# A feed-forward stage moved inside its branches, with its edge corrections on another engine

**Profile.** The page is one execution under the profiler, slowest core; times in us unless marked ns, Lnnn a source line. Parts: engine busy times, 40 slices in busy tenths (PEclk is TensorE's granted clock), DMA queues, the critical chain, the costliest instruction groups (busy, mean ns, idle before and its releaser), DMA issues.

```text
span 443.3 us, 14226 instructions
## 1 busy us (share of the span) xinstructions
PE 410.0 (92%) x5918; PEld 278.1 (63%) x5918; DVE 382.6 (86%) x615; ACT 311.0 (70%) x360; POOL 82.9 (19%) x119
## 2 busy tenths in 40 slices
PE   1999997799999999999999999999999987899976
PEld 1666674466657766666666676676666744576764
DVE  4789999978978879879879879879879898999995
ACT  2466677457788866766767667666756687999985
POOL 2266554930000120010120010101001010212110
PEclk9999999899999999999999999999999996999999
DMA  7702000611211211111111111211101000000102
GB/s 225 210 1 73 1 1 16 212 39 37 74 37 38 71 33 46 62 38 50 61 38 50 61 38 41 71 37 39 50 25 50 4 0 4 0 26 26 49 24 72
DMA packets 27587, 22.52 MB, mean 51 GB/s; under 512 B 7232, under 2 KB 27268, under 8 KB 27524
## 3 DMA queue, kind: packets, MB, share of 16 engines
q1 hardware_dynamic: 26112, 21.59, 15.2%
q10 hardware_dynamic: 1412, 0.01, 0.2%
HBM read 6.91 MB, written 2.10 MB: 20 GB/s over the span
## 4 chain that ended last, share of the span: by engine, by line
PE 48%; DVE 29%; ACT 13%; issue 5%; DMA 3%; ACTq 0%; SPq 0%; POOL 0%; DVEq 0%; POOLq 0%
DVE arena L718 17%; PE sc L1626 10%; PE heads L1643 5%; ACT arena L1265 5%; PE heads L1644 4%; PE heads L1645 4%; PE heads L1452 4%; PE sc L1463 3%; PE sc L1732 3%; ACT qq L1343 2%; PE by L1531 2%; DMA kst<-kk 2%; ACT qq L1351 2%; PE bx L1463 2%; PE by L1463 2%
## 5 line engine op out<-in xcount | busy, mean ns | idle before, releaser
L1265 ACT ACTIVATE arena<-sc,kb 128x1024 f32<-128x1024 f32 x160 | 169.9, 1113 | 78.1 <-PE sc L1626 78.1
L718 DVE SCALAR_TENSOR_TENSOR arena<-arena 128x1024 bf16<-128x1024 f32 x160 | 191.9, 1230 | 33.5 <-ACT arena L1265 33.5
L1643 PEld LDWEIGHTS heads<-v,arena 128*128 128x128 bf16 x1280 | 117.6, 97 | 41.5 <-issue 27.6
L1643 PE MATMUL heads<-v,arena 128*128 128x65 f16 x1280 | 131.9, 194 | 4.7 <-DVE arena L718 2.7
L1644 PE MATMUL heads<-v,arena 128*128 128x64 f16 x1280 | 130.9, 195 | 0.0
L1645 PE MATMUL heads<-v,arena 128*128 128x65 f16 x1280 | 130.3, 193 | 0.0
L1626 PE MATMUL sc<-qs,kst 64*128 64x512 f16 x960 | 118.5, 379 | 3.7 <-DVE kk L660 1.6
L1644 PEld LDWEIGHTS heads<-v,arena 128*128 128x128 bf16 x1280 | 119.4, 98 | 0.1
L1645 PEld LDWEIGHTS heads<-v,arena 128*128 128x128 bf16 x1280 | 119.4, 99 | 0.0
L1626 PEld LDWEIGHTS sc<-qs,kst 64*128 64x128 f16 x960 | 40.1, 94 | 49.7 <-issue 5.1
L496 POOL TENSOR_TENSOR ss<-ss,halves 128x16 f32<-128x16 f32 (+1 forms) x10 | 27.4, 2740 | 24.6 <-DVE ss L638 24.6
(11 more groups left out here) (213 smaller groups left out, 599.6 us busy)
## 6 DMA issues: line engine op xcount, KB each, us to landing
kst<-kk SPq DMA_DIRECT2D x80, 128.0 KB, 2.0
xs<-in_x SPq DMA_DIRECT2D x8, 256.0 KB, 5.1
qs<-qq SPq DMA_DIRECT2D x16, 128.0 KB, 2.0
out<-cbuf SPq DMA_DIRECT2D x7, 256.0 KB, 2.1
xs<-in_ctx SPq DMA_DIRECT2D x6, 256.0 KB, 5.9
xs<-in_L_ffn_w SPq DMA_DIRECT2D x1, 1024.0 KB, 6.3
cbuf<-in_L_ffn_w SPq DMA_DIRECT2D x1, 1024.0 KB, 8.3
arena<-in_L_xattn_W_kv SPq DMA_DIRECT2D x2, 256.0 KB, 4.8
```

The lines of the kernel that those rows point to most:

```text
L718: e.scalar_tensor_tensor(out=rest[:, j, :, :], in0=prob[:, j, :, :], scalar=SHRINK, in1=probh[:, j, :, :], op0=ALU.mult, op1=ALU.subtract) ...
L1265: a_.activation(prob[:, j, :, :], sc[(j + 1) % 2][:, :, :], ACT.Exp, bias=kb[:, bass.ds(i * QUAD + j, 1)]).then_inc(exp_done[j], 1)
L1643: t_.matmul(o, hi, row[:, 0:OW], start=first and sub == 0, stop=False, skip_group_check=True)
```

**Starting point.**

- median of three runs: 444.51 us (442.61 to 444.76)
- the profiled execution: 445.12 us, span 443.3 us
- TensorE busy: 410.0 us (92%)
- VectorE busy: 382.6 us (86%)
- ScalarE busy: 311.0 us (70%)
- GpSimd busy: 82.9 us (19%)

**Task.**

```python
def act_quant(x):
    scale = 127.0 / jnp.clip(jnp.max(jnp.abs(x), axis=-1, keepdims=True), 1e-05)
    return jnp.clip(jnp.round(x * scale), -128, 127) / scale
...
h = bit_linear(x, w1)                       # 2048 x 256 -> 2048 x 1024, act_quant(x) in it
h = depthwise_conv1d(h.transpose(0, 2, 1), conv_w, conv_b)   # 3 taps along the tokens, in 4 groups of 512
h = silu(h.transpose(0, 2, 1))
return bit_linear(h, w2)                    # 2048 x 1024 -> 2048 x 256, act_quant(h) in it
...
x = x + attention(context, layernorm(x), mask, ...)
x = x + feed_forward(layernorm(x), w1, conv_w, conv_b, w2)
```

**Change tried.** The whole feed-forward list of TensorE becomes one function that is called at the end of each of the three branches, and so does VectorE's. `edge_taps` goes from VectorE's list to GpSimd's, between the scales. The lists of VectorE, ScalarE and TensorE get new orders.

```diff
 GpSimd
+            def edge_taps(n, k):
+                js = slice(2 * k, 2 * k + 2)
+                pool.wait_ge(s["edge_step"], n + 1)
+                pool.wait_ge(s["taps_done"], n * J + 2 * k + 2)
+                c = ct[n % 3][:, js, 0:FB:FB - 1]
+                g.tensor_tensor(c, c, edges[:, js, :], ALU.add).then_inc(s["edge_done"], 1)
...
-            for i in range(2):
-                prep_scale(NB - 2 + i, slice(2 * i, 2 * i + 2))
-            for n in range(NF):
-                for t in range(FT):
-                    scale_back(n, t)
+            edge_taps(0, 0)
+            edge_taps(0, 1)
+            prep_scale(NB - 2, slice(0, 2))
+            prep_scale(NB - 1, slice(2, 4))
+            edge_taps(0, 2)
+            edge_taps(0, 3)
+            scale_back(0, 0)
+            edge_taps(1, 0)
+            edge_taps(1, 1)
+            scale_back(0, 1)
+            scale_back(0, 2)
+            edge_taps(1, 2)
+            edge_taps(1, 3)
+            scale_back(0, 3)
...
 VectorE, block 0, and the loop of the blocks 1 to 3 (in feed_forward(), at the end of each branch)
                 left_tap(0, 3)
+                edge_products(0)
                 right_tap(0, 3)
                 add_attention(NB - 2)
-                edge_taps(0, 0)
                 row_stats(NB - 2, 0)
-                edge_taps(0, 1)
...
+                left_tap(0, 7)
                 late_scale(0)
...
                 late_high(0)
-                edge_taps(0, 2)
                 late_low(0)
-                left_tap(0, 7)
-                late_scaled_back(1)
                 right_tap(0, 7)
+                late_scaled_back(1)
                 late_high(1)
-                edge_taps(0, 3)
                 late_low(1)
                 for n in range(1, NF):
...
                     left_tap(n, 2)
-                    edge_taps(n, 0)
-                    right_tap(n, 2)
                     left_tap(n, 3)
-                    largest(n - 1, 1)
-                    right_tap(n, 3)
+                    right_tap(n, 2)
                     left_tap(n, 4)
-                    if n > 1:
-                        result(n - 2, 3)
+                    right_tap(n, 3)
+                    largest(n - 1, 1)
                     right_tap(n, 4)
-                    edge_taps(n, 1)
                     left_tap(n, 5)
                     largest(n - 1, 2)
+                    if n > 1:
+                        result(n - 2, 3)
                     right_tap(n, 5)
                     left_tap(n, 6)
                     left_tap(n, 7)
                     right_tap(n, 6)
-                    edge_taps(n, 2)
                     right_tap(n, 7)
                     result(n - 1, 0)
-                    edge_taps(n, 3)
                     largest(n - 1, 3)
                     result(n - 1, 1)
                 largest(3, 0)
-                whole(2, 3)
                 result(2, 2)
+                whole(2, 3)
                 largest(3, 1)
-                largest(3, 2)
                 result(2, 3)
+                largest(3, 2)
...
 ScalarE
             late_norm(0)
+            center(0, 7)
             late_norm(1)
             late_rounding(0)
-            center(0, 7)
             center(1, 0)
             late_rounding(1)
             silu(0, 2)
-            center(1, 1)
             rows_t(NB - 2)
             silu(0, 3)
+            center(1, 1)
             rows_t(NB - 1)
...
                 center_ahead(n, 5)
+                silu(n, 1)
                 quantize(n - 1, 1)
-                silu(n, 1)
...
 TensorE
-            def first_block():
+            def feed_forward():
...
                 hidden(1, 0)
+                hidden(1, 1)
+                late_rows_first(0)
+                hidden(1, 2)
+                hidden_edges(1)
+                late_rows_first(1)
+                for n in range(1, NF):
+                    tokens_first(n - 1, 0)
...
             with pe.If(quads + find_largest < XP // 2 + 2):
                 path(XP // 2 + 1)[1](False)
-                first_block()
+                feed_forward()
             with pe.Else():
...
-            hidden(1, 1)
-            late_rows_first(0)
...
                     tokens_first(n - 1, 1)
-                    if n > 1:
-                        second_product(n - 2, 3)
                     hidden_first(n - 1, 0)
                     hidden_ahead(n, 5)
-                    hidden_ahead(n, 6)
+                    if n > 1:
+                        second_product(n - 2, 3)
                     tokens_first(n - 1, 2)
+                    hidden_ahead(n, 6)
                     hidden_ahead(n, 7)
...
                 hidden_first(3, 0)
-                tokens_first(3, 2)
                 second_product(2, 3)
+                tokens_first(3, 2)
                 tokens_first(3, 3)
```

More of the change, by code:

```diff
@@ L557, in _ @@
                     prep_scale(b)
-            for i in range(2):
-                prep_scale(NB - 2 + i, slice(2 * i, 2 * i + 2))
-            for n in range(NF):
-                for t in range(FT):
-                    scale_back(n, t)
+            edge_taps(0, 0)
[12 more added lines that the diff above has]
+            scale_back(0, 3)
+            scale_back(1, 0)
+            edge_taps(2, 0)
+            edge_taps(2, 1)
+            scale_back(1, 1)
+            scale_back(1, 2)
+            edge_taps(2, 2)
+            edge_taps(2, 3)
+            scale_back(1, 3)
+            scale_back(2, 0)
+            edge_taps(3, 0)
+            edge_taps(3, 1)
+            scale_back(2, 1)
+            scale_back(2, 2)
+            edge_taps(3, 2)
+            edge_taps(3, 3)
+            scale_back(2, 3)
+            scale_back(3, 0)
+            scale_back(3, 1)
+            scale_back(3, 2)
+            scale_back(3, 3)
         @block.vector
@@ L912, in keys_and_first_quad, with left_tap, right_tap @@
                     remainder(0, 3)
+            def left_tap(n, j):
+                dve.wait_ge(s["center_ready"], n * J + j + 1)
+                c = ct[n % 3][:, j, 1:FB]
+                e.scalar_tensor_tensor(out=c, in0=hb[(n * J + j) % 3][:, 0:FB - 1], scalar=cw[:, j, 0:1], in1=c,
+                                       op0=ALU.mult, op1=ALU.add).then_inc(s["left_ready"], 1)
+            def right_tap(n, j):
+                dve.wait_ge(s["left_ready"], n * J + j + 1)
+                c = ct[n % 3][:, j, 0:FB - 1]
+                e.scalar_tensor_tensor(out=c, in0=hb[(n * J + j) % 3][:, 1:FB], scalar=cw[:, j, 2:3], in1=c,
+                                       op0=ALU.mult, op1=ALU.add).then_inc(s["taps_done"], 1)
@@ new lines, in edge_products, with largest @@
+            def edge_products(n):
+                dve.wait_ge(s["edge_ps"], n + 1)
+                e.tensor_tensor(edges[:, :, :], edge_bank(n), cw[:, :, 0:3:2], ALU.mult).then_inc(s["edge_step"], 1)
+            def largest(n, t):
+                m = n * FT + t
+                dve.wait_ge(s["ut_ps"], m + 1)
+                e.tensor_reduce(fu[:, 0, t:t + 1], ut[turned(n, t)], AX.X, ALU.max, apply_absolute_value=True).then_inc(s["scale_step"], 1)
+                if m < BY_POOL:
+                    return
+                dve.wait_ge(s["scale_step"], steps_before(m) + 1)
+                e.tensor_scalar(fu[:, 1, t:t + 1], fu[:, 0, t:t + 1], QUANT_EPS, 1.0 / 127.0, ALU.max, ALU.mult).then_inc(s["scale_step"], 1)
+                dve.wait_ge(s["scale_step"], steps_before(m) + 2)
+                e.reciprocal(fu[:, 2, t:t + 1], fu[:, 1, t:t + 1]).then_inc(s["uscale_late"], 1)
@@ new lines, in result, with whole @@
+            def result(n, t):
+                m = n * FT + t
+                dve.wait_ge(s["scale_back"], m + 1)
+                dve.wait_ge(s["o_ps"], m + 1)
+                wait(dve, stored[m // BT % 2], m // BT // 2 * 16)
+                e.scalar_tensor_tensor(out=ores[m // BT % 2][:, m % BT, :], in0=product_bank(n, t), scalar=fu[:, 3, t:t + 1], in1=xs[:, m, :],
+                                       op0=ALU.mult, op1=ALU.add).then_inc(s["res_ready"], 1)
+            def whole(n, t):
+                m = n * FT + t
+                dve.wait_ge(s["uqt_ps"], m + 1)
+                dve.wait_ge(s["o_ps"], m - 1)
+                e.tensor_scalar(uq[t % 2], uqt[turned(n, t)], -HALF_AT, None, ALU.add).then_inc(taken(m)[0], 1)
@@ new lines, in late_shift, with late_largest @@
+            def late_shift(i):
+                b = NB - 2 + i
+                dve.wait_ge(s["rstd2_ready"], b + 1)
+                cols = slice(2 * i, 2 * i + 2)
+                e.scalar_tensor_tensor(out=fq[:, 1, cols], in0=fmv[:, cols, 0], scalar=-1.0, in1=frs[:, 1, cols], op0=ALU.mult, op1=ALU.mult).then_inc(late_step[i], 1)
+            def late_largest(i):
+                dve.wait_ge(late_normed[i], 1)
+                e.tensor_reduce(fq[:, 0, 2 * i:2 * i + 2], y_late[i], AX.X, ALU.max, apply_absolute_value=True).then_inc(late_step[i], 1)
@@ new lines, in late_scale, with late_inverted, late_scaled_back @@
```

(237 more changed lines are left out.)

**Predicted.** The prediction took VectorE and ScalarE, both nearly full, to trade places on the path in the last 95 us. Sum: 444.5 - 1.9 (join) - 0.9 (edge corrections) = 441.7 us, 8 times in 10 between 439.9 and 443.8.

**Outcome.** Run time stayed within half a per cent, down by 0.24%.

The kernel after takes 443.01 us (median of 20 runs, 442.43 to 444.14), the kernel before 443.9 us (20 runs). The ratio is 0.9976, 95% interval 0.9966 to 0.9986: 1.07 us faster by the ratio, 0.89 us between the medians, where 2.8 us were forecast. The profiled execution took 443.33 us with a span of 441.5 us. Every trace here is of one execution.

The account below looks back on a forecast made before the run.

Parts of the forecast that it names:

- The join: Where TensorE leaves its branch: its 2.34 us stand should go, ending VectorE's 1.70 us wait; counted at 1.9 us.
- The edge corrections: Feed-forward loop: sixteen corrections leaving VectorE free 1.1 to 1.6 us of it; counted 0.3 us for each of three blocks.
- a cap: Feed-forward blocks: ScalarE, 17.98 us a block with about half a microsecond idle, limits the corrections' gain to 0.3 us each.
- The end: Last stores after the last result: the prediction gave no cost to leaving the branch there.
- The way to the other side: Feed-forward loop: GpSimd handover of some 0.3 us before each of twelve activations holds ScalarE up, 3.6 us, giving 446.2 us.
- The new orders: Orders at the end: counted as nothing, since one product moved ahead of a transpose may cost what it gives.

**Why less than half of the forecast gain came.**

The main cause of the 0.24% gain is that one stand of TensorE, with the slow stretch behind it, is gone from the join of the branches. In the kernel before, TensorE left its branch in the middle of the feed-forward stage and stood 2.34 us on the chain of waits; with the list inside the branch it runs on. That is worth 1.90 us, of which 0.93 us are lost again at the end. With the lists moved alone, and edge corrections and all orders as before, the kernel took 443.03 us, as the whole change does (443.01 us). With the corrections and orders alone it took 444.67 us, 1.0019 times the kernel before.

**The join, forecast at 1.9 us: right.** From the last attention work on VectorE to the first quantization (the front) the kernel before takes 32.86 us and the one after 30.96 us, 1.90 us less. The path was right too: VectorE works on through the stand and waits only behind it, 1.70 us for the first transposes, and this wait is gone. The prediction took the run of TensorE between the stand and those transposes as it stood. It did not see that the granted clock fell to half in the stand. In the kernel before, by stretches of 2 us (busy time and instructions of TensorE, its weight loads, VectorE, ScalarE and GpSimd, then the granted clock, third from the end):

```profile
368.00:370.00 2.00, 0.00 (x1) 0.04 (x2) 2.00 (x6) 2.00 (x5) 0.00 (x0) 0.72 0.00 0
370.00:372.00 2.00, 2.00 (x8) 0.90 (x9) 2.00 (x7) 0.89 (x2) 0.00 (x0) 0.50 0.03 8
...
374.00:376.00 2.00, 2.00 (x43) 1.78 (x42) 1.18 (x2) 0.78 (x1) 0.00 (x0) 0.57 0.03 8
```

From 370.00 to 376.88 us the chain holds six groups of TensorE work, 6.88 us. At the full clock the same groups take about 4.4 us (an estimate, from the starts of these groups with only the lists moved, if nothing else holds them up). The transposes would then have been done near 374.4 us, and VectorE ends its last tap only at 375.22. So by this estimate the stand made VectorE wait only because the clock fell with it. No run holds the clock, so the share of the two is not shown.

**The Trainium skill on the stand.** Its page "Runtime: NRT & Kernel Launch", section "Instruction fetch mechanics", says that a taken branch whose target lies outside the code that is loaded stalls the engine until a DMA has fetched it. The trace of the kernel before agrees that code was fetched there: in the 4.5 us around the stand queue 8, one of the queues of kind "instruction", moved two packets and the data queues none. But the first moved at 367.3 us, as the last product inside the branch ended, and the second at 370.5 us, when TensorE was already running again; what fills the 2.7 us behind the first packet is not shown.

**The edge corrections, forecast at 0.9 us: wrong, they are worth nothing.** This is the first step that failed. VectorE was relieved, by 0.23 to 0.26 us in each 18 us block, where a quarter of 1.1 to 1.6 us, 0.28 to 0.40 us, had been reckoned. But the period of the blocks stayed at 17.98 us, and from the first quantization to the last result the kernel takes 61.30 us before, 61.28 us after, 61.32 us with only the lists moved, and 61.31 us with only the corrections and orders changed. I had named ScalarE as a cap and still paid 0.3 us a block, taking its half microsecond of idle time as something that VectorE holds up. The idle 0.28 to 0.30 us of it that the trace names in a block ends on TensorE. VectorE's freed time turned into a longer wait before a result (0.66 us before, 0.89 us after).

**What sets the period instead** is ScalarE, busy 17.69 of 17.98 us, together with a run of TensorE work without a gap (14.3 us in the chain of the kernel after) that hands to ScalarE and takes from it. With 0.6 us less ScalarE work a block the period fell only to 17.83 us; with half of the second products gone from TensorE in two blocks, to 17.75 us, where ScalarE is full; with both, to 17.55 and 17.41 us. VectorE's work was under all of these: 17.0 to 17.3 us before and after, and 17.15 of the 17.41 us.

**The end, counted as nothing: wrong by 0.93 us.** This is the second step that failed, and it was left out of the sum altogether, though it follows from the same reading. A list moved into the branch no longer leaves it in the middle of the stage, it leaves it at the end, among the last stores. Three code packets then move in the last 4 us, the last two stores land in 2.8 us instead of 1.7 us, and the time from the last result to the end grows from 2.19 to 3.12 us. With the branches exchanged, so that the taken one runs straight into the end, no code packet moves there, the stores land in 1.7 us and the gap is 2.18 us, though the kernel then takes 449.07 us because entering its branch costs more. In all five kernels that leave the branch there the gap is 2.76 to 3.12 us, in the three that do not it is 2.16 to 2.19 us. So leaving the branch is the cause. That the transfers of code hold up part of the store is a guess from their place just ahead of it; it was not tried apart.

**The way to the other side, a GpSimd handover that holds ScalarE up: it did not happen.** A correction takes 0.20 us on GpSimd, and ScalarE is as busy in a block as before (17.69 us), with no idle time shown before any `silu` in the loop.

**The new orders, counted as nothing: right inside the branches, not behind the join.** With the lists inside the branches the front takes 30.92 us in the old orders and 30.82 to 31.36 us in the new ones. With the lists behind the join, orders and corrections lengthen it from 32.86 to 33.56 us.

Sum of what was found: 1.90 us won at the join, 0.02 us in the loop, 0.93 us lost at the end, so 0.99 us; timed, 0.24% of 443.9 us is 1.07 us. That 443.01 us lies inside the stated range of 439.9 to 443.8 us is in part luck: the sum started from 444.5 us, the median of three runs, where 20 runs of the kernel before give 443.9 us, so 0.6 us of the way down from 444.5 is no gain at all.

**What to carry to other kernels.**

A stand that the profile books as issue, where an engine's code leaves a branch, is worth taking off the path, but the jump only moves: look at what runs where it lands, and a jump among the last stores is not free. Read the granted clock behind a stand before pricing it: here the work behind it ran at half the clock, and that may have cost as much as the stand. When one engine is busy all but 0.3 us of a loop's period, work taken off another need not buy anything, however full that one looks; ask which engine's idle time ends on which before paying for it. Measure a stage between marks that both kernels share, since here the two executions differed by 0.81 us before the stage began.

**What was not expected of the hardware.**

Entering the branch that stands last cost much more than the join, where TensorE stood 2.34 us before the change. With the branches exchanged VectorE was idle 6.33 us and TensorE 4.24 us ahead of the attention, where they are idle 0.83 and 1.59 us in the kernel after, and the last group of the attention started 7.10 us later.

The granted clock differs between executions of the same list. With the new orders TensorE is idle 3.25 us in the front, waiting for a tap. In four of the five executions the clock then fell to half, that is 1.2 GHz, and in one it did not. In the kernel after, by stretches of 2 us (columns as above):

```profile
366.00:368.00 2.00, 1.88 (x6) 0.61 (x7) 2.00 (x8) 1.52 (x3) 0.20 (x1) 0.66 0.00 0
368.00:370.00 2.00, 2.00 (x13) 1.03 (x11) 1.97 (x5) 2.00 (x4) 0.12 (x1) 0.50 0.00 0
```

The four matmuls behind that idle stretch, in the kernel after, with less work on ScalarE, and with less work on TensorE:

```profile
366.12 1.41 PE L1757 MATMUL bx<-arena,w1t 128*128 128x512 f16 x4 [3.25 <-DVE kk L962]
```

```profile
365.49 1.86 PE L1757 MATMUL bx<-arena,w1t 128*128 128x512 f16 x4 [3.25 <-DVE kk L962]
```

```profile
367.58 1.03 PE L1757 MATMUL bx<-arena,w1t 128*128 128x512 f16 x4 [3.25 <-DVE kk L962]
```

The front took 30.96, 31.36 and 30.82 us in these three. In the other two executions, with both cuts and with the branches exchanged, the four matmuls took 1.83 and 1.86 us and the front 31.34 and 31.36 us. So here the fallen clock goes with up to 0.54 us of front; with VectorE nearly full, most of TensorE's slower work is hidden. With only the lists moved TensorE has several short waits in place of the long one (0.84, 1.61, 0.49, 0.67 and 1.31 us) and kept the full 2.4 GHz in the profiled execution, and the front took 30.92 us.
